# Window attention on eight cores: the input normalised on VectorE, its split moved to Pool, and the projections and group averages reordered

## The diff under test

Normalising `later` goes from Pool to VectorE, behind the two subtractions of the maximum. Rounding to `xn_hi` goes from ScalarE to Pool, directly ahead of the remainder. On VectorE the channel statistics of a strip (`x1_stats`, `chunk_stats`) move from between maximum and subtraction to behind the first sum of probabilities. TensorE makes Q ahead of K, and ScalarE copies Q first, K's odd half next and K's even half later. The group averages stand in the second transpose bank in place of the K bank, and wait for its copy. The aggregation of A's statistics comes one step earlier (phase 1, and `STAT_LEAD` one more).

```diff
--- before.py
+++ after.py
@@ -43,7 +43,7 @@
 TOTAL = IMAGES * STRIPS
 LAG = 2 * STRIPS
 LEAD = 2 * STRIPS
-STAT_LEAD = LEAD - 3
+STAT_LEAD = LEAD - 2
 GN_EPS = 1e-5
 TABLE_SIDE = 2 * WS - 1
 SCALE = {"A": float(CH) ** -0.5, "B": float(HD) ** -0.5}
@@ -119,7 +119,7 @@
 
 
 
-CHAN, MEAN, PAD, SPREAD, VAR = 2, 3, 3, 4, 4
+CHAN, MEAN, PAD, SPREAD, VAR = {"A": 1, "B": 2}, 3, 3, 4, 4
 
 
 def at_phase(step, phases, body, order="AB"):
@@ -167,7 +167,7 @@
         q_bank, k_bank = [ctx.enter_context(nc.psum_tensor(f"{b}_bank", [128, 512], F32)) for b in ("q", "k")]
         o_banks = ctx.enter_context(nc.psum_tensor("o_banks", [128, 2, 512], F32))
         v_bank, y_bank = pt_banks[:, 0, :], q_bank
-        stat_cols = k_bank[:, TOK:TOK + 2]
+        stat_cols = pt_banks[:, 1, 0:2]
         stat_col = {s: stat_cols[:, i:i + 1] for i, s in enumerate("AB")}
 
 
@@ -304,14 +304,14 @@
         def stat_copy(act):
             return lambda phase, s, image: (mean_copy if phase == MEAN else var_copy)(act, s, image)
 
-        def group_averages(pe, step, nxt):
+        def group_averages(pe, step, prev):
 
             for phase, product in ((MEAN, group_means), (VAR, group_variances)):
                 together = []
                 at_phase(step, (phase,), lambda phase, s, image: together.append((s, image)))
                 if together:
-                    if nxt is not None:
-                        at_least(pe, k_copied, 2 * nxt.n + 2)
+                    if prev is not None:
+                        at_least(pe, pt_copied, 2 * prev.n + 2)
                     product(pe, together)
 
         def stat_copied(pe):
@@ -325,24 +325,6 @@
         def heads_of(st, half):
 
             return probs[st.n % 2][:, 2 * half:2 * half + 2]
-
-        def normalise(engine, queue, st):
-
-
-            s, strip = st.stream, st.strip
-            at_least(queue, v_done, st.n - 2)
-            img = strip // STRIPS
-            queue.wait_ge(stats_cur[s], img * 2 + 2)
-            if s == "B":
-                queue.wait_ge(x1_padded, img * 3 + 3)
-            off = ring_at(strip)
-            start = SHIFT * PITCH + SHIFT if s == "A" else 0
-            v = rows(xr if s == "A" else x1r, off + start, 0)
-            src = bass.AP(v.tensor, v.offset, [v.ap[0], [WS, WINS], [PITCH, WS], [1, WS]])
-            dst = xn[st.n % 3][:, :].rearrange("p (w q) -> p w q", q=WPAD)[:, :, 0:N]\
-                .rearrange("p w (i j) -> p w i j", j=WS)
-            engine.tensor_scalar(dst, src, cur_mean[s][:, :], cur_rstd[s][:, :],
-                                    ALU.subtract, ALU.mult).then_inc(norm_done, 1)
 
         def load_weights(queue, s):
 
@@ -454,9 +436,13 @@
                 for to, of in ((cur_mean[s], gmean[s]), (cur_rstd[s], grstd[s])):
                     nc.gpsimd.tensor_tensor(to[:, :], of[:, :], zero[:, :], ALU.add).then_inc(stats_cur[s], 1)
 
-            def low_part(st):
-
-
+            def split_input(st):
+
+
+                pool.wait_ge(norm_done, st.n + 1)
+                at_least(pool, k_done, st.n)
+                nc.gpsimd.tensor_copy(xn_hi[:, :].rearrange("p (w q) -> p w q", q=N), windows_of(xn[st.n % 3]))\
+                    .then_inc(hi_done, 1)
                 pool.wait_ge(hi_done, st.n + 1)
                 nc.gpsimd.tensor_tensor(
                     xn_lo[:, :].rearrange("p (w q) -> p w q", q=N), windows_of(xn[st.n % 3]),
@@ -479,16 +465,13 @@
 
             spread_of("A", 0)
             publish("A", 0)
-            pool.wait_ge(norm_done, 2)
 
             def step(u, before, prev, cur, nxt, after, later):
                 if later is not None and later.strip % STRIPS == 0:
                     publish(later.stream, later.strip // STRIPS)
                 at_phase(cur, (SPREAD, PAD), statistics)
-                if later is not None and later.n > 1:
-                    normalise(nc.gpsimd, pool, later)
                 if after is not None:
-                    low_part(after)
+                    split_input(after)
                 if cur is not None:
                     normalise_probs(cur, 0)
                     normalise_probs(cur, 1)
@@ -539,12 +522,6 @@
                 nc.scalar.copy(v_sb[st.n % 3][:, :, :].rearrange("p b c -> p (b c)"), v_bank[:, :])\
                     .then_inc(v_copied, 1)
 
-            def high_part(st):
-
-                at_least(act, norm_done, st.n + 1)
-                nc.scalar.copy(xn_hi[:, :].rearrange("p (w q) -> p w q", q=N), windows_of(xn[st.n % 3]))\
-                    .then_inc(hi_done, 1)
-
             def take_outputs(st, a):
 
                 at_least(act, o_done, st.n + 1)
@@ -563,18 +540,17 @@
                 if nxt is not None:
                     if nxt.stream == "B" and nxt.strip == 0:
                         act.wait_ge(weights_ready["B"], 1)
-                    copy_keys(nxt, 0)
                     copy_queries(nxt)
                 if prev is not None:
                     copy_probs(prev, 0)
-                if after is not None:
-                    high_part(after)
+                if nxt is not None:
+                    copy_keys(nxt, 1)
                 if prev is not None:
                     copy_probs(prev, 1)
                 if cur is not None:
                     exponentials(cur, 0)
                 if nxt is not None:
-                    copy_keys(nxt, 1)
+                    copy_keys(nxt, 0)
                 if cur is not None:
                     exponentials(cur, 1)
                 at_phase(cur, (MEAN, VAR), stat_copy(act), order="BA")
@@ -632,8 +608,26 @@
 
             prepare_weights("A")
             dve.wait_ge(buffers_set, 1)
+            def normalise(st):
+
+
+                s, strip = st.stream, st.strip
+                at_least(dve, v_done, st.n - 2)
+                img = strip // STRIPS
+                dve.wait_ge(stats_cur[s], img * 2 + 2)
+                if s == "B":
+                    dve.wait_ge(x1_padded, img * 3 + 3)
+                off = ring_at(strip)
+                start = SHIFT * PITCH + SHIFT if s == "A" else 0
+                v = rows(xr if s == "A" else x1r, off + start, 0)
+                src = bass.AP(v.tensor, v.offset, [v.ap[0], [WS, WINS], [PITCH, WS], [1, WS]])
+                dst = xn[st.n % 3][:, :].rearrange("p (w q) -> p w q", q=WPAD)[:, :, 0:N]\
+                    .rearrange("p w (i j) -> p w i j", j=WS)
+                nc.vector.tensor_scalar(dst, src, cur_mean[s][:, :], cur_rstd[s][:, :],
+                                            ALU.subtract, ALU.mult).then_inc(norm_done, 1)
+
             for n in range(2):
-                normalise(nc.vector, dve, step_at(n))
+                normalise(step_at(n))
 
             def add_table(st):
 
@@ -712,6 +706,14 @@
             def step(u, before, prev, cur, nxt, after, later):
                 if cur is not None:
                     row_max(cur)
+                    subtract_max(cur, 0)
+                    subtract_max(cur, 1)
+                if later is not None and later.n > 1:
+                    normalise(later)
+                if before is not None:
+                    add_residual(before)
+                if cur is not None:
+                    sum_probs(cur, 0)
                 earlier = step_at(u - 3)
                 if earlier is not None and earlier.stream == "A":
                     x1_stats(earlier)
@@ -723,18 +725,13 @@
                 if cur is not None and cur.stream == "A" and cur.strip + STAT_LEAD < TOTAL:
                     chunk_stats(cur.strip + STAT_LEAD)
                 if cur is not None:
-                    subtract_max(cur, 0)
-                    subtract_max(cur, 1)
-                if before is not None:
-                    add_residual(before)
-                if cur is not None:
-                    sum_probs(cur, 0)
                     invert_sums(cur, 0)
                     sum_probs(cur, 1)
                     invert_sums(cur, 1)
                 if nxt is not None:
                     add_table(nxt)
-                at_phase(cur, (CHAN,), lambda phase, s, image: channel_stats(s, image))
+                for stream in "AB":
+                    at_phase(cur, (CHAN[stream],), lambda phase, s, image: s == stream and channel_stats(s, image))
 
             walk(step)
 
@@ -832,23 +829,23 @@
 
             def step(u, before, prev, cur, nxt, after, later):
                 if nxt is not None:
-                    at_phase(prev, (MEAN, VAR), stat_copied(pe))
                     if nxt.stream == "B" and nxt.strip == 0:
                         pe.wait_ge(weights_ready["B"], 1)
                     at_least(pe, hi_done, nxt.n + 1)
-                    project(nxt, k_bank, 1).then_inc(k_done, 1)
                     at_least(pe, y_taken, nxt.n - 3)
                     project(nxt, q_bank, 0).then_inc(q_done, 1)
+                    project(nxt, k_bank, 1).then_inc(k_done, 1)
                 if prev is not None:
                     if cur is not None:
```

(3 more changed lines are left out.)

## The computation

```python
def _gn(v, G=32, eps=1e-5):
    g = v.reshape(B_, H_, W_, G, C_ // G)
    m = jnp.mean(g, axis=(1, 2, 4), keepdims=True)
    s = jnp.var(g, axis=(1, 2, 4), keepdims=True)
    return ((g - m) / jnp.sqrt(s + eps)).reshape(v.shape)
...
    qkv = xw @ qkv_w + qkv_b                       # xw: windows of 49 tokens, 128 channels
    attn = jnp.einsum('whqd,whkd->whqk', q, k) * hd ** (-0.5)
    attn = jax.nn.softmax(attn + rel_bias[None], axis=-1)
    out = jnp.einsum('whqk,whkd->whqd', attn, v)
    out = out @ proj_w + proj_b
...
    x = x + _L0_conv_ref(_gn(x), ...)
    x = x + _L1_conv_ref(_gn(x), ...)
```

## Where the time went without the edit

| what | value |
|---|---|
| median time | 743.3 us (743.14 to 743.39) |
| profiled execution: time / span of its slowest core | 742.32 / 740.5 us |
| spans of the 8 cores | 737.9 to 740.5 us |
| mean granted TensorE clock of the cores | 0.986 to 0.991 |
| TensorE busy (matmul) | 708.2 us, 96% |
| VectorE busy | 663.4 us, 90% |
| ScalarE busy | 649.6 us, 88% |
| Pool busy | 578.3 us, 78% |
| chain that ended last | PE 82%, ACT 8%, DVE 4%, issue 3% |

### Profiler output for the unedited kernel

One profiled execution on the slowest core, in us unless ns is written; L12 is line 12 of the kernel. 1 busy time (PEld: TensorE's weight loads), 2 busy tenths in 40 slices (PEclk: granted clock), 3 DMA queues, 4 the chain that ended last, 5 costly groups with the idle time before them and its releaser, 6 DMA issues.

```text
span 740.5 us, 36346 instructions; the slowest of 8 cores (737.9 to 740.5 us)
## 1 busy us (share of the span) xinstructions
PE 708.2 (96%) x15440; PEld 613.9 (83%) x15440; DVE 663.4 (90%) x1352; ACT 649.6 (88%) x1442; POOL 578.3 (78%) x642
## 2 busy tenths in 40 slices
PE   4799999999999999999999999999999999999995
PEld 4688888888888888888888888888888888888884
DVE  4689989989999899999999999998998988998994
ACT  1589989989999899989999899998999989989994
POOL 2587887787887889787887788878788878888761
PEclk9899999999999999999999999999999999999998
DMA  7400220011111011111111101000000000010111
GB/s 207 125 20 4 50 56 25 26 47 49 31 48 47 26 48 42 51 35 47 36 42 49 47 26 53 26 14 24 25 14 24 27 16 22 25 37 35 44 38 46
DMA packets 22313, 30.58 MB, mean 41 GB/s; under 512 B 4823, under 2 KB 21000, under 8 KB 22152
## 3 DMA queue, kind: packets, MB, share of 16 engines
q1 hardware_dynamic: 21032, 27.85, 12.5%
q10 hardware_dynamic: 1120, 0.40, 0.2%
HBM read 15.36 MB, written 12.85 MB: 38 GB/s over the span
## 4 chain that ended last, share of the span: by engine, by line
PE 82%; ACT 8%; DVE 4%; issue 3%; DMA 2%; ACTq 0%; SPq 0%; POOL 0%
PE low_banks L776 15%; PE low_banks L802 12%; PE o_banks L818 12%; PE q_bank L830 12%; PE low_banks L788 11%; PE k_bank L764 6%; ACT k_pair L526 3%; PE k_bank L767 3%; PE k_bank L765 3%; PE q_bank L767 2%; PE q_bank L765 2%; PE q_bank L764 2%; ACT probs_t L521 2%; DMA ident<-in_ident 1%; ACT probs L513 1%
## 5 line engine op out<-in xcount | busy, mean ns | idle before, releaser
L471 POOL TENSOR_TENSOR probs<-probs,inv_sums 128x392 f32<-128x392 f32 x256 | 214.6, 851 | 107.8 <-DVE inv_sums L709 100.4
L701 DVE TENSOR_REDUCE sums<-probs 128x8 f32<-128x392 f32 x256 | 140.6, 549 | 11.9 <-ACT probs L513 11.4
L513 ACT ACTIVATE probs<-logits 128x392 f32<-128x392 f32 x256 | 139.8, 546 | 5.5 <-DVE logits L670 5.4
L461 POOL TENSOR_TENSOR xn_lo<-xn,xn_hi 128x392 fp32r<-128x392 f32 x128 | 120.9, 944 | 28.5 <-ACT xn_hi L545 27.0
L670 DVE TENSOR_TENSOR logits<-low_banks,neg_max 128x392 f32<-128x392 f32 x256 | 131.0, 554 | 1.0
L521 ACT COPY probs_t<-low_banks 128x392 f32<-128x392 f32 x256 | 126.3, 494 | 3.0 <-PE low_banks L788 2.9
L662 DVE TENSOR_REDUCE neg_max<-low_banks 128x16 f32<-128x784 f32 x128 | 124.7, 974 | 4.5
L788 PE MATMUL low_banks<-ident,probs 113*113 113x113 f32 x1024 | 123.6, 264 | 2.6 <-POOL probs L471 2.5
L788 PEld LDWEIGHTS low_banks<-ident,probs 113*113 113x113 f32 x1024 | 122.1, 179 | 3.5 <-POOL probs L471 2.8
L776 PE MATMUL low_banks<-k_pair,q_t 64*49 64x98 f32 x4096 | 115.2, 249 | 4.3 <-ACT k_pair L526 4.2
L344 POOL TENSOR_SCALAR xn<-x1r,cur_mean_B,cur_rstd_B 128x392 f32<-128x392 f32 x64 | 109.3, 1708 | 1.3 <-issue 1.3
(11 more groups left out here) (95 smaller groups left out, 1221.5 us busy)
## 6 DMA issues: line engine op xcount, KB each, us to landing
out<-y_t SPq DMA_DIRECT2D x64, 196.0 KB, 1.9
xr<-in_x SPq DMA_DIRECT2D x56, 206.5 KB, 3.4
xr<-in_x SPq DMA_DIRECT2D x8, 295.0 KB, 3.8
bias_tab<-in_bias_rev SPq DMA_DIRECT2D x49, 0.8 KB
mask_tab<-in_mask SPq DMA_DIRECT2D x1, 392.0 KB, 8.0
w_qkv_B<-in_qkv_w_B SPq DMA_DIRECT2D x1, 192.0 KB, 7.4
w_qkv_A<-in_qkv_w_A ACTq DMA_DIRECT2D x1, 192.0 KB, 6.3
group_avg<-in_group ACTq DMA_DIRECT2D x1, 64.0 KB, 3.4
```

The source lines that it names most:

```text
L471: nc.gpsimd.tensor_tensor(heads, heads, inv, ALU.mult).then_inc(probs_done, 1)
L513: nc.scalar.activation(heads_of(st, half).rearrange("p h j k -> p j h k")[:, :, :, 0:N], logits[:, half], ACT.Exp).then_inc(exp_done, 1)
L701: nc.vector.tensor_reduce(sums[:, 2 * half:2 * half + 2, :].rearrange("p h j -> p (h j)"), heads_of(st, half).rearrange("p h j k -> p (h j ...
```

## Expected

VectorE was taken to become the bound: 48 mixed pairs at 0.34 us more cost 16 us, the first sixteen steps 2 us, the last sixteen nothing; 743.3 + 18 gives about 761 us, range 748 to 775 us.

## Timing with the edit

New time over old: 1.0054, so slower.

The changed kernel took 746.96 us in the median (745.12 us the fastest), the kernel before 743.14 us beside it. The ratio is 1.0054, 95% interval 1.0028 to 1.008: slower by about half a per cent, some 4 us, where 18 us were forecast. The ratio leaves out one execution of the changed kernel at 761.64 us, in which four cores ran at a lower granted clock (0.92 to 0.96).

A forecast was written before the change was run, and what follows sets the result against it.

The forecast's parts named there:

- VectorE becomes the bound: Steady part: with two normalisations a pair needs 11.07 us on VectorE, about 11.3 with half the gaps, against TensorE's 10.72.
- A normalisation takes 0.43 us behind its neighbour: VectorE, one per step: 0.48 us each at the start, counted as 0.43 because back-to-back instructions overlap a little.
- VectorE already needs 10.21 us of a pair: Steady part before the change: VectorE busy 40.85 of 42.90 us, 10.21 of a 10.72 us pair, leaving 0.51 us of room.
- Stalls need not be added: typical pairs against today's mean of 10.98 us: Mixed pairs: TensorE's slack and the moved averages shorten stalls, so none added; 48 pairs cost 0.34 us each, 16 us.
- The first sixteen steps add 2 us, the last sixteen nothing: First sixteen steps, all A: VectorE as loaded as in the mixed part, 2 us more; last sixteen, all B: room.
- The moves off ScalarE and the new order buy little: Steady part: 1.71 us of a step off Pool and 0.54 off ScalarE buy little, as neither engine limits there.
- TensorE is busy for all of 42.90 us: Steady part before the change: TensorE sets the pace, busy throughout eight steps of 42.90 us, 10.72 us a pair.

## Review

### Why the forecast had the direction right and the size wrong

The forecast was 18 us slower, for one reason: VectorE gets a normalisation in each step and becomes the bound; the other parts were counted at nothing. Measured were about 4 us slower. The main cause of the measured outcome is a sum of two opposite parts. The normalisation on VectorE costs 11 to 12 us: moved alone it took the kernel from 743.0 to 755.2 us, and put back on Pool in the changed kernel it left 735.8 us in place of 747.0. The other parts give back 7 to 8 us. So of the 14 us between forecast and measurement 6 are the normalisation's price and 8 the other parts.

**"VectorE becomes the bound": right.** Its share of the chain that ended last went from 4% to 50%, and it is busy for 97.5% of the steady part. With the normalisation alone the share was 58%.

**"A normalisation takes 0.43 us behind its neighbour": right where nothing collides.** Start to start it takes 0.39 to 0.44 us. In 13 of their 75 us, though, the normalisations were longer than 0.48 us each, beside Pool: 28 of 128 were held up, and each of the 28 ended 0.22 to 0.23 us behind a remainder. Where Pool's instruction for the remainder ran from 505.19 to 506.14 us, the normalisation started at 505.28 and ended at 506.37. Where VectorE was first, Pool's rounding took 0.73 us in place of 0.51. The Trainium skill, page "SBUF — State Buffer", section "SBUF: two separate sides", describes a pair of ports shared by VectorE and GpSimd as an exclusive lock, held for a whole instruction by whichever starts first, when VectorE's instruction is of a two-port mode or, against a GpSimd instruction that reads SBUF, has two inputs in SBUF. The trace agrees in that each engine held the other up, but in 8 of the 28 cases the remainder is recorded as starting 0.03 to 0.05 us behind the normalisation that it held up; which mode the normalisation runs in no run here shows. The forecast did not foresee the collision, but it is not what the size hangs on: with the normalisation one place later on VectorE, behind the residual, the excess fell from 13 to 4 us and the time stayed at 746.3 us; the residual, now earlier, waited for its product in 56 of 128 steps, and TensorE had more of the chain than VectorE (52% and 21%).

**"VectorE already needs 10.21 us of a pair": wrong, and the mis-sized term.** This was the busy time, and half of the gaps, 0.25 us, was added to it. Of the pair's busy time before, part was overlap lost to short waits for other engines (in one step three such waits lost 0.5 us, and 0.19 us of it was listed as idle). In a step without any wait, VectorE's work apart from the normalisation takes 4.59 us with the short mask and 5.20 us with the long table, 9.8 us a pair. With two normalisations at about 0.4 us that is 10.6 us, and a pair of the changed kernel away from the image boundaries lasts 10.67 us (11 of the 47 mixed pairs), less than the 10.72 us that TensorE needed before. Forecast were 11.3 us.

That the normalisation alone came within 6 us of the forecast was in part luck, two errors against each other: the base was 0.66 us a pair too high (10.21 + 0.25 against 9.8), but collisions with Pool, 22 us over all normalisations of that kernel, were not foreseen and no stall was added. Its mean mixed pair came out at 11.17 us where 11.3 were forecast.

**"Stalls need not be added: typical pairs against today's mean of 10.98 us": half right.** The mean before was indeed 10.99 us. But the stalls did not vanish in VectorE's time: the changed kernel's mean pair is 11.09 us against 10.67 for one without them. Per pair this is 0.1 us more than before where 0.34 were forecast, 5 us over the mixed part in place of 16. And these 5 us are about what four pauses of TensorE cost on that core, none of which the kernel before has: without the four pairs that contain them the mean is 10.96 us. By this estimate from the trace the change without the pauses would have been about as fast as the kernel before; no run took them away.

**"The first sixteen steps add 2 us, the last sixteen nothing": close.** They came out at +1 and -2 us. The last sixteen became shorter, 5.25 us a step in place of 5.36 away from image boundaries, which the forecast excluded by taking TensorE to be busy with nothing but work.

**"The moves off ScalarE and the new order buy little": right for the steady pair, wrong for the time.** Rounding on Pool alone gave 739.0 us. With it the steady pair stayed at 10.72 us; the gain lies in two of the eight pairs of an image, those with the group averages, which fell by 0.4 us each. Statistics behind the first sum, another bank for the group averages and an earlier aggregation brought 735.4 us. These two are the 8 us; the runs do not split the second one further. The forecast had counted shorter stalls only as slack that VectorE's bound would swallow. Q ahead of K added nothing in the time of the slowest core (735.8 us), though it shortens TensorE's step.

**Why "TensorE is busy for all of 42.90 us" was no proof that it did not wait.** In the kernel before, ScalarE's copy of Q ended at 355.56 us, and the first weight load of the output projection, which waits for it, started at 355.60:

```profile
354.73 0.96 PE L788 MATMUL low_banks<-ident,probs 113*113 113x113 f32 x8
354.98 0.58 ACT L533 ACTIVATE q_t<-q_bank,b_q_scaled_A 128x392 f32<-128x392 f32 x1
...
355.60 0.19 PEld L830 LDWEIGHTS q_bank<-o_t,w_proj_B 128*128 128x128 f32 x1
```

With the normalisation on Pool, in two kernels that differ in the order of K and Q, the output projection lasts 0.84 us of the chain that ended last with K first and 0.67 with Q first, and the step 5.36 and 5.20 us. The 0.17 us wait was hidden, for the transposes in front are drawn as running until 355.69. The Trainium skill, page "Perfetto Trace Analysis", section "Summary: the profiler window per engine type", says that TensorE's recorded end is an estimate. The trace agrees so far as the listed busy time showed no gap where the next load started 0.04 us behind the copy.

**What stays open.** In the kernels with Q first TensorE stands still a few times for 0.7 to 2.4 us, waiting for no semaphore. The longest in the changed kernel is in the middle of the scores:

```profile
488.13 0.51 PEld L773 LDWEIGHTS low_banks<-k_pair,q_t 64*49 64x49 f32 x21
...
490.47 0.34 PEld L773 LDWEIGHTS low_banks<-k_pair,q_t 64*49 64x49 f32 x11 [1.83 <-issue]
```

After 21 of 32 loads it pauses, and VectorE then waits 1.91 us for the scores. The pauses go with the packets of one queue. The page of the changed kernel lists

```profile
q8 instruction: 123, 2.02, 1.2%
```

and the trace has 120 of these packets of 16 KB between 30 and 725 us on a core, one every 5.8 us. Over the eight cores of the changed kernel TensorE has 50 pauses of over 0.6 us without a semaphore there, and 49 of them end 2.2 to 3.0 us behind the start of such a packet. The kernel before has as many packets and no such pause, so a packet alone does not make one; what else it takes is open, and no run tried it. All waits for issue, short ones included, sum to 20 us in the changed kernel between 30 and 725 us and to 3 before. With K first and all else but the normalisation as changed they were 6 us, with one such pause. That they eat part of what Q first saves fits the nearly equal times with Q or K first, but no run removed them alone. How the 11 us of the normalisation divide into its 0.4 us a step, its collisions and the slack it used up is not settled either, since the one run on it exchanged a collision for another wait.

### What to carry to other kernels

To ask whether a nearly full engine can take one more instruction, do not start from its busy time: look for a step in which none of its instructions waits, add up start to start, and compare that with the period. An engine at 95% may have 9% of room (9.8 of 10.72 us here), and one at 100% may be waiting in every step; compare the start of an instruction with the end of what it needs. Where a change has several parts, price each: here one cost 11 us and two others gave 8 us back, and the best of the kernels run here, 735.4 us, leaves the costly part out. And where the rest is a few microseconds, look for single long pauses before explaining it by the work: here four pauses were worth about 5 us.

### What the runs showed of the hardware

- A normalisation of 128x392 float32 from SBUF to SBUF on VectorE and Pool's instructions on the same kind of tile hold each other up: 0.48 us alone, up to 1.22 us where the remainder began 0.05 us after it; in each of the 28 cases in the changed kernel it ended 0.22 to 0.23 us behind the remainder. Pool's rounding goes from 0.51 to 0.73 us where VectorE came first.
- Of 50 pauses of TensorE of over 0.6 us that no semaphore explains (all cores of the changed kernel, 30 to 725 us) 49 ended 2.2 to 3.0 us behind the start of a 16 KB packet of the queue that the profile calls q8, instruction.
- TensorE's granted clock fell after one pause and not after a longer one. The columns are the stretch in us, its length, TensorE's busy time and products, the granted clock, the busy share of DMA and GB/s; the weight loads stood still for 1.67 us until 223.62 us, and for 1.83 us until 490.47 us.

```profile
210.00:221.00 11.00, 10.97 (x290) 1.00 0.21 60
223.60:226.00 2.40, 2.38 (x8) 0.56 0.02 7
226.00:230.00 4.00, 4.00 (x93) 0.84 0.06 22
230.00:236.00 6.00, 6.00 (x153) 1.00 0.20 57
490.50:493.00 2.50, 2.50 (x26) 1.00 0.02 7
```

Behind the first pause the clock was mostly at the lower of its two levels (1.2 and 2.4 GHz), with products of 128x392 at 0.53 us in place of 0.34, and it was full again from 230 us, so this pause cost more than its own length. Behind the second the clock stayed full. What decides it no run here shows.
